# Four-layer graph stack: the f16 halves of two graphs in one operation, softmax shares over all 128 rows, and a new order on every engine

**Profiler page.** The page is one execution under the profiler, slowest core; times in us unless marked ns, Lnnn a source line. Parts: engine busy times, 40 slices in busy tenths (PEclk is TensorE's granted clock), DMA queues, the critical chain, the costliest instruction groups (busy, mean ns, idle before and its releaser), DMA issues. The chain is left out here.

```text
span 569.7 us, 15301 instructions
## 1 busy us (share of the span) xinstructions
PE 550.8 (97%) x4309; PEld 401.1 (70%) x4309; DVE 516.9 (91%) x2412; ACT 450.8 (79%) x1292; POOL 327.7 (58%) x568
## 2 busy tenths in 40 slices
PE   7999999999999999999999999999999999999873
PEld 3656677777777777777777777777777777778652
DVE  6799999999999999999999999999999999999983
ACT  4689788887888888888888888888888788777743
POOL 1677666555555656565565656555565655565645
PEclk9899999999999999999999999999999999999995
DMA  8622020110211012121101212120100000000012
GB/s 328 244 87 94 2 94 1 42 54 2 76 58 43 34 56 75 58 75 57 55 32 47 75 58 76 56 64 30 40 20 20 21 20 20 20 12 28 20 39 92
DMA packets 17417, 33.14 MB, mean 58 GB/s; under 512 B 1715, under 2 KB 10166, under 8 KB 17334
## 3 DMA queue, kind: packets, MB, share of 16 engines
q1 hardware_dynamic: 17046, 31.63, 16.9%
q10 hardware_dynamic: 288, 0.52, 0.2%
HBM read 23.76 MB, written 8.39 MB: 56 GB/s over the span
## 5 line engine op out<-in xcount | busy, mean ns | idle before, releaser
L834 PE MATMUL bank<-w_hi,xt 128*128 128x256 f16 (+3 forms) x1792 | 401.8, 297 | 4.2 <-ACT xt L579 2.0
L834 PE MATMUL bank<-w_lo,xt 128*128 128x256 f16 (+3 forms) x896 | 262.4, 297 | 0.0
L834 PEld LDWEIGHTS bank<-w_hi,xt 128*128 128x128 f16 x1792 | 172.8, 98 | 72.7 <-issue 3.5
L420 POOL TENSOR_TENSOR rstd<-veps,minus_half 128x4 f32<-128x4 f32 x78 | 79.9, 1025 | 100.1 <-DVE veps L711 88.4
L435 POOL TENSOR_TENSOR x<-x,s 128x256 f32<-128x256 f32 x64 | 48.1, 752 | 124.4 <-ACT s L492 124.4
L834 PEld LDWEIGHTS bank<-w_lo,xt 128*128 128x128 f16 x896 | 87.9, 98 | 33.7
L600 DVE BATCH_NORM_STATS2 bst<-x 128x6 f32<-128x256 f32 x256 | 101.4, 411 | 0.1
L614 DVE SCALAR_TENSOR_TENSOR x<-bank,pcol,x 128x256 f32<-128x256 f32 x128 | 55.5, 473 | 2.9 <-PE bank L834 1.4
L554 ACT ACTIVATE y<-bank 128x256 f32<-128x256 f32 x64 | 24.5, 383 | 37.7 <-PE bank L834 37.7
L529 ACT ACTIVATE xt<-bank 128x256 f16<-128x256 f32 x64 | 24.5, 383 | 29.8 <-PE bank L875 29.5
L429 POOL TENSOR_TENSOR s<-s,bias 128x256 f32<-128x256 f32 x64 | 47.8, 747 | 0.0
(11 more groups left out here) (121 smaller groups left out, 1211.8 us busy)
## 6 DMA issues: line engine op xcount, KB each, us to landing
x<-in_x SPq DMA_DIRECT2D x16, 512.0 KB, 4.9
out_x<-x SPq DMA_DIRECT2D x32, 256.0 KB, 2.3
xt_f<-in_x_t SPq DMA_DIRECT2D x15, 512.0 KB, 4.3
adj<-in_adj_t SPq DMA_DIRECT2D x16, 256.0 KB, 4.5
x<-in_w ACTq DMA_DIRECT2D x2, 256.0 KB, 4.2
xt_f<-in_x_t SPq DMA_DIRECT2D x2, 256.0 KB, 4.5
adj<-in_w1a SPq DMA_DIRECT2D x1, 512.0 KB, 6.1
adj<-in_wqk SPq DMA_DIRECT2D x1, 512.0 KB, 8.1
```

The lines of the kernel that those rows point to most:

```text
L420: gp.tensor_tensor(rstd[:, 1:5, t], veps[:, 1:5, t], minus_half[:], ALU.pow).then_inc(rstd_done, 1)
L834: m = mm(dst, left(a), right(b), start=first and n == 0, stop=last and n == 2, skip_group_check=True)
```

**Timings so far.**

| | us |
|---|---|
| median of 3 runs | 571.5 (571.33 to 571.88) |
| profiled execution, device time | 571.61 |
| its span | 569.7 |
| PE (TensorE matmul) busy | 550.8 (97%) |
| DVE (VectorE) busy | 516.9 (91%) |
| ACT (ScalarE) busy | 450.8 (79%) |
| POOL (GpSimd) busy | 327.7 (58%) |

**Task.**

```python
def softmax_layer_2(X, adj, mask, Wqk, Wv):
    q, k = jnp.split(X @ Wqk, 2, axis=-1)
    agg = adj @ (k * mask[:, :, None])
    w = inv_scale * mask * jnp.einsum('bid,bid->bi', q, agg)
    return jax.nn.softmax(w, axis=1)[:, :, None] * (X @ Wv)

x = _layernorm(x + L0(x, adj, W))            # relu([x, A x / deg] W^T)
x = _layernorm(x + L1(x, adj, ...))          # three hops, A * exp(leaky_relu(sj + si)) as weights
x = _layernorm(x + softmax_layer_2(x, ...))
x = _layernorm(x + softmax_layer_3(x, ...))  # sum((q k^T) * A) as logits
```

**Patch.** The high and low halves of x^T and of A are made for two graphs by one operation, every second step, into buffers that are deeper (`xt0` 4 instead of 2 graphs, `a16` 14 instead of 13). `pexp` and `pdiag` get 128 rows that GpSimd fills with zeros once; the softmax still writes four rows, and the matmul that brings the shares back now runs over all 128 rows. The statements of all engines are laid out anew: the stages (`L0` to `OUT`) keep their numbers, but operations move within a step or across its end (the last normalization by three steps, GpSimd's loop as a whole by one with its order kept, a few set-up operations). Cut to its core:

```diff
-FIRST, LAST = HEAD - 1, G + OUT + 1
+FIRST, LAST = HEAD - 1, G + OUT + 3
-NA = DOT3 - HEAD + 1
+NA = (DOT3 - HEAD) // 2 * 2 + 2
-        xt0 = sb("xt0", [P, 2, 2, D], F16)
+        xt0 = sb("xt0", [P, 4, 2, D], F16)
-        pexp = sb("pexp", [4, 2, P])
+        pexp = sb("pexp", [P, 2, P])
-        pdiag = sb("pdiag", [4, 2, 4])
+        pdiag = sb("pdiag", [P, 2, 4])
 GpSimd
+            gp.memset(pexp[:], 0.0).then_inc(zeros_ready, 1)
+            gp.memset(pdiag[:], 0.0).then_inc(zeros_ready, 1)
...
 ScalarE
-                    sc.activation(pexp[:, k % 2, :], b_ay[0:4, SOFT:SOFT + P], ACT.Exp, bias=nmax[:, k, :],
+                    act.wait_ge(zeros_ready, 2)
+                    sc.activation(pexp[0:4, k % 2, :], b_ay[0:4, SOFT:SOFT + P], ACT.Exp, bias=nmax[:, k, :],
...
-                if (g := at(s, HEAD)) is not None:
-                    sc.activation(a16[:, g % NA, 0, :], adj[:, g, :], ACT.Copy, scale=A_SCALE).then_inc(a_hi, 1)
+                if (g := at(s, HEAD)) is not None and g % 2 == 0:
+                    sc.activation(a16[:, g % NA:g % NA + 2, 0, :], adj[:, g:g + 2, :], ACT.Copy, scale=A_SCALE)\
+                        .then_inc(a_hi, 1)
...
-                if (g := at(s, OUT)) is not None:
+                if (g := at(s - 3, OUT)) is not None:
 VectorE
-                if (g := at(s, HEAD)) is not None:
-                    dve.wait_ge(a_hi, g + 1)
+                if (g := at(s - 1, HEAD)) is not None and g % 2 == 0:
+                    dve.wait_ge(a_hi, g // 2 + 1)
+                    v.scalar_tensor_tensor(out=a16[:, g % NA:g % NA + 2, 1, :], in0=adj[:, g:g + 2, :], scalar=A_SCALE,
+                                           in1=a16[:, g % NA:g % NA + 2, 0, :], op0=ALU.mult, op1=ALU.subtract)\
+                        .then_inc(a_lo, 1)
...
+                if (g := at(s, HEAD)) is not None and g % 2 == 0:
+                    dve.wait_ge(xt0_hi, g // 2 + 1)
+                    wait(dve, xw0_done, g - 2)
+                    v.scalar_tensor_tensor(out=xt0[:, g % 4:g % 4 + 2, 1, :],
+                                           in0=xt_f[:, g % XTF:g % XTF + 2, :, :].rearrange("p g c n -> p g (c n)"),
+                                           scalar=X_SCALE, in1=xt0[:, g % 4:g % 4 + 2, 0, :], op0=ALU.mult, op1=ALU.subtract)\
+                        .then_inc(xt0_lo, 1)
...
-                    v.tensor_scalar(pdiag[:, k % 2, :], ident[0:4, 0:4], pinv[:, k, :], 1.0 / SCALE,
+                    v.tensor_scalar(pdiag[0:4, k % 2, :], ident[0:4, 0:4], pinv[:, k, :], 1.0 / SCALE,
```

More of the change, by code:

```diff
@@ L68 @@
 SCORES = 1
-LO1B = 0
-LO1A = 0
-BIAS = 2
+LO1B = 1
+LO1A = 2
+BIAS = 3
 SUM_QK2 = 2
@@ L74 @@
 LO2 = 5
-CENTRE3 = 3
-LO3 = 10
+CENTRE3 = 4
+LO3 = 9
 XTF = 4 * QUAD
@@ L329, in gnn_stack @@
         pinv_done = sem("pinv_done")
+        zeros_ready = sem("zeros_ready")
         pdiag_done = sem("pdiag_done")
@@ L408, in _ @@
             for s in range(FIRST, LAST):
+                if (g := at(s - 3, RES1)) is not None:
+                    pool.wait_ge(hi2_done, g + 1)
+                    gp.tensor_tensor(nat2[:, g % NAT2, 1, :], x[:, g, :], nat2[:, g % NAT2, 0, :], ALU.subtract)\
+                        .then_inc(lo2_done, 1)
+                if 0 <= s - 3 < G + STAT3:
+                    t = col(s - 3)
+                    wait(pool, veps0_done, s - 2)
+                    wait(pool, veps_done, s - 2 - RES1, G + STAT3 - RES1)
+                    gp.tensor_tensor(rstd[:, 1:5, t], veps[:, 1:5, t], minus_half[:], ALU.pow).then_inc(rstd_done, 1)
+                if (g := at(s - 2, RES1)) is not None:
+                    pool.wait_ge(relu1_done, g + 1)
+                    gp.tensor_tensor(x[:, g, :], x[:, g, :], s1[:, g % 2, 0:D], ALU.add).then_inc(res_done[1], 1)
+                if (g := at(s - 2, MIX1)) is not None:
+                    if g == 0:
+                        pool.wait_ge(bias_ready, 1)
+                    pool.wait_ge(s1_done, g + 1)
+                    gp.tensor_tensor(s1[:, g % 2, 0:D], s1[:, g % 2, 0:D], bias1[:], ALU.add).then_inc(biased_done, 1)
+                if (g := at(s - 2, L0)) is not None:
+                    if g % QUAD == 0:
+                        pool.wait_ge(x_loaded[g // QUAD % 4], 16 * (g // QUAD // 4 + 1))
+                    pool.wait_ge(relu0_done, g + 1)
+                    gp.tensor_tensor(x[:, g, :], x[:, g, :], s0[:, g % 2, 0:D], ALU.add).then_inc(res_done[0], 1)
+                if 0 <= s - 3 < G + STAT3:
+                    t = col(s - 3)
+                    pool.wait_ge(rstd_done, s - 2)
+                    for n in (1, 0):
+                        gp.tensor_scalar(nb[:, n, t:t + 1], mv[:, 3 + n, t, 0:1], rstd[:, 3 + n, t:t + 1], -1.0,
+                                         ALU.mult, ALU.mult).then_inc(nb_done, 1)
                 if s == CENTRE_QK2:
@@ L414, in _ @@
                                          ALU.add, ALU.mult).then_inc(wqk2_centred, 1)
[L415 to L424, removed]
-                if (g := at(s - 1, MIX1)) is not None:
[L426 to L444, removed]
+                if (g := at(s - 1, MIX1)) is not None:
                     r = g % 2
@@ L461, in _ @@
             for s in range(FIRST, LAST):
-                if s == HI1A:
-                    act.wait_ge(w1a_loaded, 16)
-                    sc.activation(w1[0][:, :, 0:2 * D], w1a_f, ACT.Copy, scale=SCALE).then_inc(w1a_hi, 1)
-                if (g := at(s, HEAD)) is not None:
[L466 to L473, removed]
+                if (g := at(s, MIX1)) is not None:
+                    act.wait_ge(xwa_done, g + 1)
+                    wait(act, res_done[1], g - 1)
+                    sc.activation(s1[:, g % 2, :], b_xw1[:], ACT.Copy, scale=1.0 / SCALE).then_inc(s1_done, 1)
                 if (g := at(s - 1, L2)) is not None:
@@ L477, in _ @@
                     sc.activation(ams[:, g % 2, 0, :], adj[:, g, :], ACT.Copy, scale=ms2[:, g:g + 1]).then_inc(ams_hi, 1)
[L478 to L481, removed]
+                if (k := set_at(s - 1)) is not None:
+                    act.wait_ge(nmax_done, sets_before(s - 1) + 1)
+                    act.wait_ge(zeros_ready, 2)
+                    sc.activation(pexp[0:4, k % 2, :], b_ay[0:4, SOFT:SOFT + P], ACT.Exp, bias=nmax[:, k, :],
+                                  accum_out=psums[:, k, :]).then_inc(pexp_done, 1)
+                if (g := at(s - 1, L0)) is not None:
+                    act.wait_ge(h0_done, g + 1)
+                    sc.activation(s0[:, g % 2, 0:D], s0[:, g % 2, 0:D], ACT.Relu).then_inc(relu0_done, 1)
                 if s == HEAD:
@@ L501, in _ @@
                     sc.activation(xm[:, g % 2, :], b_l2[:, 0:D], ACT.Copy, scale=ms2[:, g:g + 1]).then_inc(xm_saved, 1)
+                if (g := at(s, MIX1)) is not None:
+                    act.wait_ge(spread_done, g + 1)
+                    sc.activation(lk[:, g % 2, :], b_y1[:, D + 2:D + 2 + P], ACT.Prelu, bias=sj[:, g % 2, :],
+                                  alpha=SLOPE).then_inc(lk_done, 1)
+                if s == HI1A:
+                    act.wait_ge(w1a_loaded, 16)
+                    sc.activation(w1[0][:, :, 0:2 * D], w1a_f, ACT.Copy, scale=SCALE).then_inc(w1a_hi, 1)
                 if (g := at(s, TURN1)) is not None:
@@ L525, in _ @@
                         .then_inc(s0_hi_done, 1)
+                if (g := at(s, NORM0)) is not None:
+                    t = col(g + STAT[0])
+                    act.wait_ge(nb_done, 2 * (g + STAT[0]) + 1)
+                    sc.activation(x[:, g, :], x[:, g, :], ACT.Identity, bias=nb[:, 1, t:t + 1],
+                                  scale=rstd[:, ROW[0], t:t + 1]).then_inc(norm0_done, 1)
                 if (g := at(s, TURN3)) is not None:
@@ L530, in _ @@
                         .then_inc(hi3_done, 1)
[L531 to L538, removed]
+                if (g := at(s, RES1)) is not None:
+                    act.wait_ge(h1_done, g + 1)
+                    sc.activation(s1[:, g % 2, 0:D], s1[:, g % 2, 0:D], ACT.Relu).then_inc(relu1_done, 1)
                 if s == HI2:
@@ L560, in _ @@
                         .then_inc(s0_done, 1)
-                if (g := at(s, OUT)) is not None:
[L562 to L565, removed]
+                if (g := at(s, HEAD)) is not None and g % 2 == 0:
+                    if g % QUAD == 0:
+                        act.wait_ge(a_loaded[g // QUAD % 4], 16 * (g // QUAD // 4 + 1))
+                    wait(act, ak_done, g + 2 - NA)
+                    sc.activation(a16[:, g % NA:g % NA + 2, 0, :], adj[:, g:g + 2, :], ACT.Copy, scale=A_SCALE)\
+                        .then_inc(a_hi, 1)
                 if s == HI3:
@@ L568, in _ @@
                     sc.activation(w3[0][:], w3_f, ACT.Copy, scale=SCALE).then_inc(w3_hi, 1)
+                if (g := at(s, TURN2)) is not None:
+                    act.wait_ge(turn2_done, g + 1)
+                    wait(act, v_done[2], g + 1 - XT2)
```

(223 more changed lines are left out.)

131 lines of the change are left out of this document (6 added, 125 removed).

**After the run.** Run time went down by 2.5%.

The changed kernel takes 557.17 us (median of 4 runs, 555.98 to 558.14) against 571.42 us before in the same comparison. The ratio is 0.9748, with a 95% interval from 0.9728 to 0.9767: faster by 14.25 us.

What follows compares the result with a forecast made beforehand. TensorE's own work was taken to set the step. Sparing the idle 0.2 us at the four-row matmul in each of 34 sets, about 7 us, gave 564.5 us, 8 times in 10 between 560 and 570.

Steps and rivals of the forecast that it cites:

- TensorE sets the step and the pairs lie off the path: Steps of about 8.3 us, VectorE filling some 7.8; pairing frees a few tenths per step, none on the path.
- the matmul over four rows stalls for its row count: Around the shares: the matmul costs 0.40 us for 16 numbers, its weight load 0.21 us in "issue" instead of overlapping.
- the array is emptied where the count changes: At the shares' matmul: the array is emptied where the row count changes; over 128 rows the load should hide.
- Its gain: Shares over 128 rows: idle 0.2 us saved for each of 34 sets, about 7 us; 13.6 if the matmul cost nothing.
- The one thing that TensorE is spared is the odd matmul over four rows: On TensorE, only the shares' matmul gets cheaper; about 7 us is the whole gain.
- filling and emptying the pipeline: At the start and end of the run: should change by less than a microsecond.
- The way to a slower kernel: Lumped VectorE work: TensorE waits 0.15 us in some 75 steps, 11 us lost, about 576 us; slower by over 0.2%: 0.13.

**Why the prediction was right in direction and too small.**

**The outcome and its main cause.** The forecast was 564.5 us, between 560 and 570. The kernel went from 571.42 to 557.17 us because TensorE, which sets the step, lost two stalls of its own stream. The larger is the f32 matmul over four rows that brought the softmax shares back: with four rows put back alone in the changed kernel it took 565.71 us, 8.5 us more. The smaller is an order: with the product of A and k moved behind the f32 turn (a transposition by a matmul) alone, the kernel before took 566.83 us instead of 571.63, 4.8 us less. With the 128 rows added to that it took 558.87 us, another 8.0 us less. In the traces, 46 steady steps (from the f32 matmul of the last hop of graph 12 to that of graph 58) show the two parts add up exactly: 380.80 us before, 3.68 us less by the order and 6.36 us less by the rows, 370.76 us with both, which is also the changed kernel's time.

**That TensorE sets the step and the pairs lie off the path** was right for the steady part. VectorE's busy time fell by 31.6 us, and with the halves made singly again in the changed kernel the time was 558.06 us, with the same 370.76 us for the 46 steps.

**That the matmul over four rows stalls for its row count** was right. The changed kernel took 565.71 us with 4 and 565.75 us with 64 rows (60 of them zeros), against 557.17 with 128. That the array is emptied where the count changes is a reading that fits; no trace shows it, and whether the neighbours' count matters wasn't tried. The Trainium skill, "TensorE: Matmul & The Clock Gate", section LDWEIGHTS (loading the stationary operand), says that a load's time goes by its columns and not by its rows. The traces agree: in the changed kernel the load of a pass takes 182 ns with 4 x 128 and 191 ns with 128 x 128, so the length of the load isn't the cost.

**Its gain was mis-sized.** The prediction left 0.2 us for the two f32 passes over 128 rows and gained 0.2 us for each of 34 sets, 7 us in all. The passes cost 0.14 us, 0.25 us between the neighbours instead of 0.51, and the gain is 0.28 us a set by the 46 steps (6.36 us for 23 sets), 8.0 to 9.0 us by the runs, each against its own runs of before.

**"The one thing that TensorE is spared is the odd matmul over four rows" was the step that failed.** The new order of TensorE got no term in the sum and no reason for leaving it out: the engine was called busy all the time, and only the matmul over four rows was looked at more closely. But a stall need not show as a wait: the f32 matmul behind three 64-column f16 matmuls held TensorE for 0.51 us, and for 0.43 us behind a 256-column one. It could be seen on the page of before: two f32 groups of almost one shape, 419 and 383 ns, of which the narrower was the slower. The difference times 128 passes is 4.6 us; the run with this order alone gained 4.8. This term, put at nothing, is the larger part of what the forecast missed.

Why the f32 matmul is slower there was only argued. Its load starts 0.03 us ahead of its matmul behind the short ones (308.36 and 308.39 us, before) and 0.11 us ahead behind the wide one (308.64 and 308.75 us, after), so it may have too little to hide behind.

**The remainder.** The prediction gave filling and emptying the pipeline less than a microsecond. Each against its own runs of before, the kernel before with both parts gained 12.8 us and the changed kernel 14.25, so 1.5 us is left; the intervals of the two ratios just overlap (0.9762 to 0.9805 and 0.9728 to 0.9767). None of it lies in the steady steps. The traces, one of each kernel, differ at both ends: 0.89 us by the last-hop matmul of graph 12 (116.20 against 115.31), 1.40 us by that of graph 63 (520.09 against 518.69), and 2.6 us at the end of the span. The start seems to go with the pairs: with the halves made singly in the changed kernel, the matmul of graph 12 starts at 116.21 us. The end doesn't: that span is 554.8 us, against 554.6 with pairs and 557.2 in the kernel before with both parts. The granted clock differs there too: from 544 to 546 us it was 0.50 of full speed (1.2 GHz) in the kernel before with both parts, after 5.3 us of matmul in the 9 us ahead, and 1.00 (2.4 GHz) in the changed kernel, after 5.7 us. How much of the end is the clock, and how much the moved operations, stays open.

**The way to a slower kernel**, TensorE waiting 0.15 us a step for a VectorE that delivers later, didn't come about, but it lay close. The change makes the halves of k later on VectorE. With the product of A and k left at its old place on TensorE, the changed kernel took 578.85 us: TensorE then waited for VectorE's low half of k in every step, 9.7 us in 24 waits of its loads within 200 us, and a steady step took 0.38 us longer. The two moves belong together.

**What to carry to other kernels.**

Where TensorE is full, look for stalls in the distances between its starts, not in its busy share or its waits, and compare groups of the same shape: a group whose mean lies above its like may have a bad neighbour, as here (419 against 383 ns). A small matmul over few rows among matmuls over 128 rows can be padded with zero rows, filled once; here the padded matmul still cost 0.14 us, the bare one 0.40, and padding to 64 rows gained nothing. Before an operation is moved on the engine that sets the step, look up when the other engines deliver what it reads, and move both.

**What the runs showed that was not expected.**

- Sixty-four rows stalled TensorE as much as four: 0.52 us between the neighbours in both, 0.25 us with 128 rows.
- The same f32 matmul took 0.51 us behind three 64-column f16 matmuls and 0.43 us behind a 256-column one.
- VectorE could fill 94% of a step without TensorE's matmuls coming any later: 370.76 us for 46 steps with VectorE at 90% as at 94%.
